# A decoder layer: the store of o and the next chunk's loads issued half a leaf later on GpSimd

**Trace summary.** How to read it: one execution, slowest core, us unless ns; L and a number is a source line. 1 busy time by engine, 2 the same in 40 slices (tenths; PEclk the granted TensorE clock), 3 DMA queues, 4 the chain that set the end, 5 groups by cost and what they waited for, 6 DMA issues and landing times. The chain is left out here.

```text
span 2973.5 us, 41198 instructions
## 1 busy us (share of the span) xinstructions
PE 2083.3 (70%) x12114; PEld 1433.7 (48%) x12114; DVE 1851.6 (62%) x4462; ACT 1128.5 (38%) x2612; POOL 1001.1 (34%) x1117
## 2 busy tenths in 40 slices
PE   8999999984676776666565656799967543479700
PEld 4555555543555555544444545588723331257600
DVE  5877778766777878767677747555457581023244
ACT  2555555553555555545444434233200100112200
POOL 1344434433222323222122120344443227311275
PEclk8999999996877878778777778899988665689955
DMA  2666566662567889899999982433121501058732
GB/s 92 120 121 123 119 120 123 121 121 71 144 170 200 229 220 250 238 255 278 265 288 298 274 233 51 148 95 98 50 80 55 199 25 59 1 160 268 218 101 86
DMA packets 643375, 458.52 MB, mean 154 GB/s; under 512 B 295248, under 2 KB 584831, under 8 KB 636937
## 3 DMA queue, kind: packets, MB, share of 16 engines
q1 hardware_dynamic: 519531, 270.91, 35.2%
q0 software_dynamic: 44064, 141.64, 17.3%
q10 hardware_dynamic: 79616, 44.06, 5.0%
HBM read 246.59 MB, written 207.77 MB: 153 GB/s over the span
## 5 line engine op out<-in xcount | busy, mean ns | idle before, releaser
L384 DVE SCALAR_TENSOR_TENSOR p_y<-p_ps_proj,p_w,p_y 128x508 f32<-128x508 f32 (+2 forms) x576 | 416.0, 741 | 115.2 <-ACT p_y L298 101.7
L932 ACT ACTIVATE p_diag_o<-p_ident,p_gd 128x128 f32<-128x128 f32 x1152 | 360.3, 389 | 320.6 <-PE p_ps_o L888 318.7
L888 PE MATMUL p_ps_o<-p_ws,p_diag_o 128*128 128x128 f32 x1792 | 334.8, 348 | 170.2 <-ACT p_diag_o L932 89.3
L888 PEld LDWEIGHTS p_ps_o<-p_ws,p_diag_o 128*128 128x128 f32 x1792 | 294.7, 249 | 239.1 <-DVE p_ws L624 87.1
L234 PE MATMUL p_ps_proj<-p_x,p_w 128*128 128x512 f32 x768 | 343.1, 597 | 2.7 <-ACT p_beta_t L289 2.7
L847 PE MATMUL p_ps_z<-p_turned,p_gcol 112*32 112x128 f32 x3584 | 152.3, 305 | 226.6 <-DMA p_turned<-history 226.2
L198 POOL TENSOR_TENSOR p_kq<-p_y,p_sig 128x512 f32<-128x512 f32 x128 | 162.3, 1271 | 377.3 <-ACT p_sig L309 376.6
L574 DVE SCALAR_TENSOR_TENSOR p_zo<-p_ws,p_gd,p_zo 128x128 f32<-128x128 f32 x768 | 239.4, 346 | 3.4
L847 PEld LDWEIGHTS p_ps_z<-p_turned,p_gcol 112*32 112x32 f32 x3584 | 97.9, 120 | 290.7 <-DMA p_turned<-history 254.1
L568 DVE TENSOR_TENSOR p_ws<-p_ws,p_dec 128x128 f32<-128x128 f32 (+2 forms) x192 | 119.0, 620 | 185.8 <-PE p_ps_o L888 185.8
L234 PEld LDWEIGHTS p_ps_proj<-p_x,p_w 128*128 128x128 f32 x768 | 142.1, 192 | 158.3 <-issue 155.0
(11 more groups left out here) (229 smaller groups left out, 3942.9 us busy)
## 6 DMA issues: line engine op xcount, KB each, us to landing
history<-p_hist SPq DMA_DIRECT2D x18, 2048.0 KB, 12.9
gram<-p_gram SPq DMA_DIRECT2D x64, 512.0 KB, 5.4
history_sums<-p_sums ACTq DMA_DIRECT2D x112, 256.0 KB, 5.2
p_zo<-history_sums POOLq DMA_DIRECT2D x28, 1024.0 KB, 11.7
p_wgu<-in_wguT SPq DMA_DIRECT2D x64, 352.0 KB
decays<-p_dec SPq DMA_DIRECT2D x64, 256.0 KB, 2.3
beta_v<-p_bv SPq DMA_DIRECT2D x64, 256.0 KB, 2.5
p_dec<-decays POOLq DMA_DIRECT2D x32, 512.0 KB, 7.1
```

Source lines behind the costliest of these rows:

```text
L384: nc.vector.scalar_tensor_tensor(out=yv[:, :, s:], in0=pv[:, :, 0:T - s], scalar=par[j % 2][:, kind, TAPS - 1 - s:TAPS - s], in1=yv[:, :, ...
L888: nc.tensor.matmul(ps_o[s // 4 % 2][:, s % 4, :], diag_o[p // DO % NDO][:, p % DO, :], rows[:, r, :], start=(s % 4 == 0 and r == 0), stop= ...
L932: last = nc.scalar.activation(diag_o[n % NDO][:, p % DO, :], ident[:], ACT.Copy, scale=gd[g][:, r, s:s + 1])
```

**Starting point.**

| what | value |
|---|---|
| median of 3 runs | 2977.6 us |
| the profiled execution | 2975.37 us |
| its span in the profile | 2973.5 us |
| PE, DVE busy | 2083.3 us (70%), 1851.6 us (62%) |
| ACT, POOL busy | 1128.5 us (38%), 1001.1 us (34%) |
| DMA, whole kernel | 458.52 MB, mean 154 GB/s |
| one late leaf, VectorE's first step to the next leaf's | 1535.71 to 1616.06 us |

**Reference program.**

```python
def step(St, inp):
    kt, qt, vt, at, bt = inp
    Sk = jnp.einsum('bhij,bhj->bhi', St, kt)
    err = Sk - vt
    Sn = at[..., None] * St - (bt[..., None] * err)[..., None] * kt[:, :, None, :]
    ot = jnp.einsum('bhij,bhj->bhi', Sn, qt)
    return (Sn, ot)
```

**Change tried.** Three groups of DMAs that GpSimd issues at the end of leaf `at` are issued in the middle of leaf `at + 1`: the store of o follows the near_w sends, and the beta_v, gram and beta loads follow the first decay load, ahead of the load for the near products and of the loads of the history sums. The waits move with them. Bytes, buffers and all other engines' programs stay as they were.

```diff
+            def load_next(at):
+
+                c, g = divmod(at, GR)
+                pool.wait_ge(u_saved[g], (c + 1) * 2 * DMA)
+                if c + 1 < ROUNDS:
+                    pool.wait_ge(kept[g], (c + 1) * 2)
+                pool.wait_ge(pair_mm, (at + 1) * 2 * PAIRS)
+                for i in range(2):
+                    pool.wait_ge(near_in[i], (at + 1) * ZB * DMA)
+                load_gram(c + 1, g)
...
             for at in range(LEAVES):
                 c, g = divmod(at, GR)
                 send_rows(at)
+                if at:
+                    store_o(at - 1)
                 if at + 1 < LEAVES:
                     load_half(at + 1, 0)
+                if 0 < at <= ROUNDS * GR:
+                    load_next(at - 1)
+                if at + 1 < LEAVES:
                     load_near(at + 1)
                 if 0 < at <= ROUNDS * GR:
                     load_sums(at - 1)
...
                     store_u(at)
                 if at + 1 < LEAVES:
                     load_half(at + 1, 1)
-                store_o(at)
-                if c < ROUNDS:
-                    pool.wait_ge(u_saved[g], (c + 1) * 2 * DMA)
-                    if c + 1 < ROUNDS:
-                        pool.wait_ge(kept[g], (c + 1) * 2)
-                    pool.wait_ge(pair_mm, (at + 1) * 2 * PAIRS)
-                    for i in range(2):
-                        pool.wait_ge(near_in[i], (at + 1) * ZB * DMA)
-                    load_gram(c + 1, g)
+            store_o(LEAVES - 1)
             for g in range(GR):
                 pool.wait_ge(o_out[g], DMA * NCHUNK)
```

**Effect.** Run time went up by 0.72%.

The kernel became slower. Median 2998.72 us after (2982.59 to 3009.7, 12 runs) against 2975.23 us before (2960.89 to 2990.84, 12 runs); ratio 1.0072, 95% interval 1.0045 to 1.0099, about 21 us. The profiled execution of after took 2986.86 us, near the lower end of its runs, so its trace shows only about half of the loss: spans 2985.1 and 2973.5 us, 11.6 us apart.

A forecast was written before the change was run, and what follows sets the result against it. The prediction took the path to run through the history loads, with TensorE waiting in program order. Saving 1.5 to 2 us in each of 14 leaves, 21 to 28 us, with nothing moving outside the recurrence, gave 2954 us, range 2915 to 2986.

The forecast's parts named there:

- Step 1: Leaf's start: 2.3 MB of store and loads compete with TensorE's little rows; moved, first history product starts 4 to 6 us earlier.
- Step 2: Middle of the next leaf: GpSimd has idle time and the loads half a leaf to land, so neither is on the path.
- Step 3: Leaf's middle: 2.3 MB collide with last history units, VectorE waits for ps_x; 1.5 to 2 us gain remains per leaf.
- the one hole: In the leaf read: the only stretch with DMA room, share 0.73 in 5 us against 1.03 over the leaf; to be filled.
- Step 4: Leaf's end: delayed last history units make sums and zo load late; at 2 us for each of 14 leaves, 3005 us.

**Why the prediction was wrong.**

The forecast was 2954 us, faster by 21 to 28 us; the measured median is 2998.72 us, slower by about 21 us (ratio 1.0072, 1.0045 to 1.0099) and outside the range of 2915 to 2986 us.

**The main cause.** GpSimd's load of beta_v (1 MB) and, with it, the gram loads now start at the middle of a leaf. At that point TensorE must still do some history units, products of rows that SyncE loads from DRAM in small loads, before the near products that VectorE waits for. The burst holds up SyncE's loads, TensorE stands, and VectorE with it. Over the 14 leaves with history TensorE waited 70.3 us for the last two units ahead of the near products, 18.7 us before. With the loads moved alone the kernel took 2990.73 us, ratio 1.0068, the whole loss (beta_v alone 1.0047, gram with beta alone 0.9998). With the same loads issued behind the loads of the history sums, so past those units, the ratio was 1.0017, the wait for the two units 21.8 us, and VectorE's wait in the middles 68.7 us, where the loads in the middle had 130.8. With only the store of o moved the kernel was faster, 2964.17 us, ratio 0.9957. TensorE's granted clock does not explain the loss: its mean over the runs was 0.818 after, but 0.818 too with the loads behind the sums, at a ratio of 1.0017 (0.823 in the runs of the kernel before beside it); and with the store alone TensorE was busy 8 us longer in the leaves than before while they were 16 us shorter.

**Step 1, what the transfers cost where they stood: right in kind, a little too large.** The forecast had TensorE's first history product of a leaf 4 to 6 us earlier. Counted from the leaf's first step it came 3.8 us earlier in the mean of 14 leaves (10.6 us, 14.3 before). VectorE's wait for TensorE in the first halves fell from 131.3 to 64.7 us, 4.8 us a leaf.

**Step 2, nothing of it goes over GpSimd's order or the loads' landing: right.** The waits at the starts of leaves for the loads from DRAM are 4.9 us in all after and 5.1 us before for zo, and 0.5 us for beta in both.

**Step 3, how much is given back: this failed.** The forecast saw the collision with the units that are due ahead of the near products, and had it return all but 1.5 to 2 us a leaf; in the traces the leaves got 0.8 us longer each. It counted five of the 13 units still to come at the near_w sends. The timeline has seven at their start (1566.81 us) and four at their end (1571.09 us), behind which the burst goes, so the collision was seen but its price was not worked out. It reasoned with total bytes: none goes away, the DMA share is 1.03 over the leaf, so the leaf can only get shorter by the one hole. Measured, the middles wait 44.6 us longer and the second halves 33.2 us, 77.8 us against the 66.6 us gained. Two things were missed.
- The share over one whole leaf hid where there was room. The leaf that was read is a full one, 0.99 in its first half. Over the 14 leaves the first halves had a share of 0.85 and the middles 0.93. The change took its bytes out of the first halves (0.70 after, 118 us of free time where there were 70, estimates from length and share) and put them where it then stood at 1.03. The hole was not filled, it grew.
- A collision is no exchange of bytes for bytes. TensorE waited 226.2 us for history rows before and 226.3 us after, but 41 us of it moved from the first halves to the stretch between them and the near products, and 21 us behind the start of the near products. What was won ahead of the middle was waited for again ahead of `p_ps_x`, and the stall behind the near products came on top.

The idea of the hole by itself is no rule either: with the same transfers put into the free first halves, behind a leaf's first history unit, the kernel took 3016.69 us, ratio 1.0148, slower still, with 266.4 us of waiting for history rows. In one early leaf of it TensorE stood 7.85 us for a unit of 80 KB, while GpSimd's queue had 62.8% of the DMA engines and SyncE's 11.2%.

**Step 4, the strongest way to a slower end: the right direction by another path.** It said that late history units would make the sums and the zo load late at the leaf's end. That wait did not grow (5.1 to 4.9 us). The sums came in another way: ScalarE's copies of them waited 66.5 us for earlier stores of sums, 6.8 us before. That need not happen for a loss, though: with beta_v moved alone it is 13.9 us, at a ratio of 1.0047.

**What stays open.** Why 1 MB of o gains about 12 us in the place where 1 MB of beta_v loses 14 us. Moving the store of o takes 40.8 us off VectorE's first-half waits and adds 23.4 us in the middle; moving beta_v takes off 27.3 us and adds 39.0 us. The store stood ahead of the loads and of the little rows that TensorE waits for, which can explain the larger gain; whether its smaller cost in the middle comes from its going first in the middle or from being a store was not tried. The two moves don't add up either: together they are at 1.0072, where 0.9957 and 1.0068 make 1.0025. Part of the loss is of another kind: in five early leaves VectorE waits 8 to 10 us for TensorE in the second half (1.9 us before), with the loads alone 7 to 8 us in two leaves; why the whole change does this in more of them was not tried. The profiled execution of after shows 11.6 us of the 21 us, and the rest was not seen in a trace.

**What to carry to other kernels.**

Before a bulk transfer is moved, ask which engine waits next for a small one at the new place, and how many of those are still outstanding. A DMA share averaged over a period, or free time in it, doesn't tell: read the share and the waits of each stretch, and count the wait that is moved as well as the one that is taken away. Move transfers one at a time: here one of two that were moved together gained 0.4% and the other lost 0.7%.

**What the runs showed of the hardware that was not expected.**

A burst from one queue took far more than an equal part of the DMA engines. In 15 us with 2.3 MB issued by GpSimd, its queue had 62.8% of the DMA engines' time with 727 packets of 3.3 KB in the mean, SyncE's 11.2% with 256 of 1.3 KB and ScalarE's 14.1% with 855 of 0.5 KB. ScalarE's stores of 256 KB land in a median of 5.2 us in the kernel before, and of 8.2 us in the middle of one late leaf (1570 to 1589 us); in the middle of that leaf in the change's trace (1579 to 1605 us), with the burst, it is 16.7 us. By the Trainium skill, page "DMA: Bandwidth & Descriptors", section "Queues, rings and completion order", the engines take turns by packets, which would give a queue with larger packets more. The mean sizes go that way, but the counts are not equal (727 packets against 256), so size alone does not make these shares, and no run here changed the packet size alone.
